# Second attention of a two-layer block: each row-maximum unit on two 32-row strips of TensorE

**Profiler page.** The page is one execution under the profiler, slowest core; times in us unless marked ns, Lnnn a source line. Parts: engine busy times, 40 slices in busy tenths (PEclk is TensorE's granted clock), DMA queues, the critical chain, the costliest instruction groups (busy, mean ns, idle before and its releaser), DMA issues.

```text
span 1849.6 us, 30683 instructions
## 1 busy us (share of the span) xinstructions
PE 1706.0 (92%) x10574; PEld 723.9 (39%) x10574; DVE 1363.6 (74%) x2397; ACT 1130.4 (61%) x2364; POOL 251.8 (14%) x337
## 2 busy tenths in 40 slices
PE   5599999999998897999789999999999999999888
PEld 3244444444444364665322222222232222222266
DVE  7678788788888164454798888888888888885287
ACT  4157676666665642333324777777777777777776
POOL 5100000002222236354610000000000000000010
PEclk9589999999999998999657999999999999999999
DMA  9445454423310011131331111111111111000000
GB/s 256 140 114 131 119 153 109 59 31 51 59 23 17 26 38 53 46 89 41 102 80 18 18 18 18 18 18 18 18 18 18 18 17 15 6 1 1 1 18 29
DMA packets 97576, 93.73 MB, mean 51 GB/s; under 512 B 47214, under 2 KB 75507, under 8 KB 95376
## 3 DMA queue, kind: packets, MB, share of 16 engines
q1 hardware_dynamic: 87360, 53.70, 16.7%
q0 software_dynamic: 9920, 37.87, 5.8%
q10 hardware_dynamic: 144, 0.20, 0.1%
HBM read 48.03 MB, written 40.86 MB: 48 GB/s over the span
## 4 chain that ended last, share of the span: by engine, by line
PE 73%; DVE 13%; issue 4%; ACT 4%; DMA 3%; POOL 2%; another core or an unknown queue 1%; SPq 0%; DVEq 0%; POOLq 0%; ACTq 0%
PE ps L866 20%; PE ps L850 18%; PE ps L817 16%; DVE rowmax L1505 8%; PE ps L1047 2%; PE ps L1027 2%; PE ps L1019 2%; PE ps L882 2%; PE ps L1037 2%; PE ps L1115 1%; PE ps L853 1%; ACT probs L1246 1%; PE ps L820 1%; DMA V<-v 1%; PE ps L757 1%
## 5 line engine op out<-in xcount | busy, mean ns | idle before, releaser
L1505 DVE TENSOR_REDUCE rowmax<-ps 128x1 f32<-128x1024 f32 (+7 forms) x1024 | 977.2, 988 | 217.4 <-PE ps L817 120.7
L1246 ACT ACTIVATE probs<-ps 128x512 f32<-128x512 f32 (+3 forms) x1280 | 604.8, 539 | 262.6 <-PE ps L853 125.6
L817 PE MATMUL ps<-K,Q 72*128 72x512 bf16 (+3 forms) x1792 | 534.3, 376 | 37.4 <-DVE rowmax L1505 14.5
L850 PE MATMUL ps<-Q,K 75*128 75x512 bf16 (+3 forms) x1792 | 555.2, 361 | 13.8 <-ACT probs L1246 6.7
L850 PEld LDWEIGHTS ps<-Q,K 75*128 75x128 bf16 x1792 | 167.7, 98 | 373.8 <-ACT probs L1246 130.0
L866 PE MATMUL ps<-probs,V 128*9 128x512 f32 (+3 forms) x2560 | 285.7, 536 | 0.0
L817 PEld LDWEIGHTS ps<-K,Q 72*128 72x128 bf16 x1792 | 158.9, 99 | 278.1 <-DVE rowmax L1505 86.8
L1246 ACT ACTIVATE wu<-ps 128x512 f32<-128x512 f32 x256 | 142.3, 611 | 41.9 <-PE ps L850 41.1
L1246 ACT ACTIVATE wg<-ps 128x512 f32<-128x512 f32 x256 | 144.0, 602 | 28.8 <-PE ps L850 27.0
L1756 DVE TENSOR_TENSOR Q<-ps,Q 128x352 f32<-128x352 f32 x78 | 40.9, 524 | 113.2 <-ACT Q L1293 76.6
L618 POOL TENSOR_SCALAR rtmp<-mv 128x4 f32<-128x4 f32 x8 | 1.6, 199 | 863.8 <-DVE mv L1421 863.8
(11 more groups left out here) (237 smaller groups left out, 1523.1 us busy)
## 6 DMA issues: line engine op xcount, KB each, us to landing
dispatch<-wg POOLq DMA_DIRECT2D x16, 1170.0 KB, 7.7
Q<-q_parts SPq DMA_DIRECT2D x288, 64.0 KB
K<-k_parts SPq DMA_DIRECT2D x144, 64.0 KB
Q<-dispatch SPq DMA_DIRECT2D x78, 65.0 KB
q_parts<-Q POOLq DMA_DIRECT2D x12, 384.0 KB, 4.0
probs<-returned SPq DMA_DIRECT2D x8, 512.0 KB, 3.9
V<-v SPq DMA_DIRECT2D x16, 144.0 KB
K<-k_parts SPq DMA_DIRECT2D x144, 16.0 KB
```

The source lines that it names most:

```text
L817: last = pe.matmul(buf[:, c:e], Q[0:CROSS, slot, j, i * P:(i + 1) * P], K[0:CROSS, slot, kj, c:e], start=True, stop=not diag)
L850: last = pe.matmul(ps[:, bank, c:HALF], K[0:KROWS, q, kj, t * P:(t + 1) * P], Q[0:KROWS, q, j, h * HALF + c:(h + 1) * HALF], start=True, s ...
L1246: act.activation(prob(l, 4 * m + j)[:, c:HALF], ps[:, B_BANKS[(4 * m + j) % 3], c:HALF], ACT.Exp, scale=SCALE).then_inc(sl["exp_done"], 1)
L1505: dve.tensor_reduce(rowmax[:, par, 8 * j + i:8 * j + i + 1], score_a(i % 2)[:, 0:hd.keys(i)], AX, ALU.max).then_inc(sl["max_done"], 1)
```

**Starting point.**

- runs, us: 1840.69, 1832.67, 1833.55; median 1833.55
- span of the profiled execution, us: 1849.6
- PE (TensorE matmul) busy: 1706.0 us, 92%, 10574 instructions
- DVE (VectorE) busy: 1363.6 us, 74%, 2397 instructions
- ACT (ScalarE) busy: 1130.4 us, 61%, 2364 instructions
- POOL (GpSimd) busy: 251.8 us, 14%, 337 instructions
- chain that ended last, by engine: PE 73%, DVE 13%, issue 4%, ACT 4%, DMA 3%
- largest lines of the chain: PV matmuls (L866) 20%, pass B (L850) 18%, pass A (L817) 16%, row maximum on DVE (L1505) 8%

**Task.**

```python
q = (x_norm @ w_q).reshape(b, n, N_HEADS, D_HEAD).transpose(0, 2, 1, 3) * rf
k = (x_norm @ w_k).reshape(b, n, KV_HEADS, D_HEAD).transpose(0, 2, 1, 3) * rf
q5 = q.reshape(b, reps, KV_HEADS, n, D_HEAD)
qkt = jnp.einsum('brkqa,bkca->brkqc', q5, k) / scale
attn = jax.nn.softmax(qkt, axis=-1)
s = jnp.einsum('brkqc,bkca->brkqa', attn, v)
```

**Change tried.** In the second attention (l == 1) a unit of pass A uses only the four largest part products, (0,0), (0,1), (1,0) and (1,1): 32 rows in place of 72. The maximum is only subtracted before Exp and divided out again, so it may be rounder than the scores. These four products lie in rows 0 to 31 of Q and K, and, by eight more loads for each group, in rows 96 to 127 as well (of K only keys 512 to 1023). The first 512 keys are multiplied on rows 0 to 31, the others on rows 96 to 127. The order of the products in the rows changes for both attentions; pass B keeps all nine. The order string of the second attention is another one.

```diff
+PRODUCTS = [(0, 0), (0, 1), (1, 0), (1, 1), (0, 2), (2, 0), (1, 2), (2, 1), (2, 2)]
+LANE = 4 * HD
+LANES = (0, 96)
...
-    "bbbbaabbpbabbabbbabbabpbabbabpbababbpbbaabbpbbababpbbababpbabbabpcbababpbabbabpbababbpbabbbtpnmsbbbaabbpbabbapbbbaappactn",
+    "bbbababbabbpabbabbapabbbapbbbaabbpbbaabbbpabbbapbaabbbpbbaabbpacbbbtbnpabbabbabpabbbabpbbaabbbpbbbaabpmsbbbapbbbaappcatn",
...
-QUAD_LOADS = 2 * SPL * SPL + 1
+QUAD_LOADS = (2 * SPL * SPL + 1, 2 * SPL * SPL + 2 * 4 + 1)
...
-                    for a in range(SPL):
+                    for n, (a, r) in enumerate(PRODUCTS):
...
+                        row, again = n * HD, LANES[1] + n * HD
+                        sp.dma_start(Q[row:row + HD, q, :, :], heads).then_inc(loaded[l][q], 16)
+                        sp.dma_start(K[row:row + HD, q, 0:keys.shape[1], :], keys).then_inc(loaded[l][q], 16)
+                        if l == 1 and again < P:
+                            sp.dma_start(Q[again:again + HD, q, :, :], heads).then_inc(loaded[l][q], 16)
+                            sp.dma_start(K[again:again + HD, q, 0:1, HALF:S], keys[:, :, HALF:S]).then_inc(loaded[l][q], 16)
...
                     w = hd.keys(i)
+                    if l == 1:
+                        for c, lane in zip((0, HALF), LANES):
+                            last = pe.matmul(buf[:, c:c + HALF], Q[lane:lane + LANE, slot, j, i * P:(i + 1) * P],
+                                             K[lane:lane + LANE, slot, kj, c:c + HALF], start=True, stop=True)
+                        last.then_inc(sl["scores"], 1)
+                        return
...
-                    pe.wait_ge(loaded[l][q], 16 * QUAD_LOADS * (b + 1))
+                    pe.wait_ge(loaded[l][q], 16 * QUAD_LOADS[l] * (b + 1))
```

More of the change, by code:

```diff
@@ L151 @@
     "bbbaabbabapababbabbbappabbababbabbabapbcabbabpbabababtppbnababbabbabbappababbababbabbpbmasbbbappcatn",
-    "bbbbaabbpbabbabbbabbabpbabbabpbababbpbbaabbpbbababpbbababpbabbabpcbababpbabbabpbababbpabbbtpnmsbbbaabbpbabbapbbbaappactn",
+    "bbbababbabbpabbabbapabbbapbbbaabbpbbaabbbpabbbapbaabbbpbbaabbpacbbbtbnpabbabbabpabbbabpbbaabbbpbbbaabpmsbbbapbbbaappcatn",
 ]
@@ L507, in load @@
                 def load(b, q):
-                    for a in range(SPL):
+                    for n, (a, r) in enumerate(PRODUCTS):
                         heads = q_parts[l][a, :, bass.ts(b, S)].rearrange("(h i) n -> i h n", i=HD)
                         heads = heads[:, 4 * q:4 * q + 4, :] if l == 0 else heads[:, q:H:KV, :]
[L513 to L519, removed]
+                        keys = k_parts[l][r, :, bass.ts(b, S)].rearrange("(h i) n -> i h n", i=HD)
+                        keys = keys[:, 4 * q:4 * q + 4, :] if l == 0 else keys[:, q:q + 1, :]
+                        row, again = n * HD, LANES[1] + n * HD
[4 more added lines that the diff above has]
+                            sp.dma_start(K[again:again + HD, q, 0:1, HALF:S], keys[:, :, HALF:S]).then_inc(loaded[l][q], 16)
                     w = (HD + 1) * (4 if l == 0 else 1)
```

**Effect.** The kernel now needs 2.6% less time.

| | before | after |
|---|---|---|
| median, us | 1833.16 | 1787.8 |
| lowest to highest, us (4 runs each) | 1832.67 to 1840.69 | 1780.33 to 1812.94 |
| ratio after / before, 95% interval | | 0.9735 [0.9702, 0.9768] |
| span of the profiled execution, us | 1849.6 | 1786.7 |

The changed kernel is 45 us faster by the medians. Measured once more on another chip beside 11 runs of the kernel before, the ratio was 0.9773 [0.9731, 0.9815]. The ratios leave out an execution that is over 1.5% above the fastest of the same kernel, here the one of 1812.94 us.

The account below looks back on a forecast made before the run. TensorE was taken to bound the second attention; per group 13.8 - 7.9 - 3.4 = 2.5 us saved, 37 us over 15 groups, with a few microseconds perhaps returned as waits, giving 1798 us, range 1762 to 1838.

Parts of the forecast that it names:

- TensorE bounds the stage: Second attention: TensorE sets the pace, busy 47.04 of 48 us; a group of 32 maximum units takes about 47.3 us.
- The two halves of a unit run side by side on two row strips: Maximum units of the second attention: halves overlap on two row strips, so 32 units cost 6.9 us instead of 13.8.
- The 0.03 us per unit: Maximum units on strips: a guessed extra for starting the second strip, bringing 32 units from 6.9 to 7.9 us.
- A change of shape: TensorE in the second attention: each change of the array's shape costs about 0.09 us; 38 more a group cost 3.4 us.
- The sum per group: Groups carrying maximum units: 13.8 - 7.9 - 3.4 = 2.5 us saved each, 37 us over 15 groups.
- VectorE and ScalarE would return a few microseconds as waits: Second attention after the change: both stand at some 40 of 45 us, close enough to give back a few microseconds.
- The 40 units ahead of the first pass B matmul gain nothing: Start of the second attention: the first 40 maximum units are paced by VectorE, so they gain nothing.
- The loads are free: Second attention: eight more loads per quad are far ahead of their use; no cost was put on them.
- The strongest way to slower: Second attention: strips do not overlap, only shape changes remain, 3.4 us x 15, about 1885 us; slower by over 0.5%: 0.14.
- Counting shape changes: Order of work in the second attention: 30 changes a group before, 68 with the new order, 83 with the old order.

**Why the prediction was right.**

I forecast 1798 us, 35 us less than before; measured were 1787.8, 45 us less. The mechanism was right. The gain of a steady group was put too low, by 1.07 us, and a loss of clock in the first group was not foreseen. The two errors have opposite signs, so part of the closeness of the number is luck.

TensorE bounds the stage: right. In 48 us of the second attention it was busy 47.04 us before and 47.33 after, and the group of 32 units went from 47.45 to 43.88 us.

The two halves of a unit run side by side on two row strips: right, and this is the main cause of the outcome. A unit took 0.43 us (two slots of 0.217); now its two matmuls start 2 to 5 ns apart and it takes one slot. That is 6.9 us a group. With both halves on one strip, and the rest as in the changed kernel, a group took 50.3 us where the clock was full, against 43.88. The 0.03 us per unit that I set aside for starting the second strip, 1.0 us a group, is not there. The Trainium skill, "TensorE: Matmul & The Clock Gate", section "Part 3: Packing small matmuls — row/col tiling", gives about 4 ns between the starts of matmuls on different strips; this trace agrees, with a median of 3 ns.

A change of shape, between the whole array, row strips and column strips, costs about 0.09 us: right in kind, 0.10 measured (three pass B matmuls take 0.75 us before a unit on strips, 0.65 before one on the whole array). The trace has the 30 and 68 changes a group that I counted; 38 more cost 3.8 us against 3.4 forecast. The Trainium skill, "TensorEngine Tiling (Array Packing)", section "Key Properties", says that a change of tiling mode drains TensorE; the trace agrees in that each change costs 0.10 us, and does not show what happens in it.

The sum per group: 6.9 less 3.8 is 3.1 us, and 3.57 was measured, against 2.5 forecast. The other 0.5 us are waits: summed from the starts of the matmuls, TensorE waited 1.5 us a group before and 1.0 after. The new order did not do it alone: with it and whole-array units TensorE still waited 1.5 us and a group took 47.45 us, no less than before.

VectorE and ScalarE would return a few microseconds as waits: this term had the wrong sign. VectorE rose from 39.67 to 42.42 busy us of 48 and entered the chain, but TensorE waited less, not more. The 14 groups after the first that carry maximum units gave 48.3 us, where 2.5 each make 35.

The 40 units ahead of the first pass B matmul gain nothing: nearly, they took 45.6 us for 47.6. The loads are free: right, the kernel before with the loads and the new row order alone had a ratio of 0.9994 [0.9973, 1.0016].

Not foreseen: the granted clock. After the experts stage it is at half, 1.2 GHz. In the kernel before it rose to 2.4 GHz 7 us behind the first pass B matmul, in the changed one 36 us behind it in one trace and 18 in another, so the first group took 58.5 and 50.4 us in place of 49.3. It thus lost 9.2 and 1.2 us, where 2.5 were to be gained. From the first maximum unit to the end the two traces gain 40.2 and 49.7 us, and the medians 45. The time of the changed kernel goes with its clock: of ten executions the shortest, 1780.33 us, had a mean granted clock of 0.951 and the longest, 1812.94, had 0.929, while eleven of the kernel before lay between 1827.21 and 1845.75 us at 0.947 to 0.956. That the others also lost it in the first group is likely but not shown, as only two were traced.

The strongest way to slower that I named, strips that do not overlap, at 1885 us, was priced without the clock. The kernel that has it (both halves on one strip) took 2181.3 us, ratio 1.1831, because the clock fell to half in the middle of the stage.

The clock is also what makes the new order necessary with the strips. Counting shape changes (I had 83 and 68; the trace has 82 and 68) priced the old order at 1.5 us a group over the new one. With strips and the old order the kernel took 1927.89 to 2137.09 us in four runs: 46.2 us a group at the full clock, but 68.3 where the clock was at half for 51 of them. Whether the changed kernel keeps its clock may thus be near an edge, and I did not see it. With serial halves in the new order the clock fell on 32 rows and held on 64 (ratios 1.1831 and 1.0315, both 50.3 us a group at the full clock; each was traced once, on different chips). So it was not TensorE's time in matmuls that decided: it was busy all along. Nor are the rows in use all of it: in a kernel whose 40 units ahead of the first group were on the whole array, with a third 72-row matmul after each, TensorE was busy there for 48.92 us of 52 and the clock stayed at half. The Trainium skill, "TensorE: Matmul & The Clock Gate", section "What's actually happening", has activity release the throttle and calls the full-clock state busy; read as busy time, that does not describe this trace.

Open: what lets the clock rise in the first group. Making TensorE busier ahead of it, with bf16 matmuls of 72 rows or fp32 ones of 128 rows whose result nobody reads, did not help while the first group's units were on strips (1800.36, 1811.86 and 1810.55 us, none faster than the changed kernel). With 16 of the first group's units on the whole array the rise came after 20 and 9 us, but the medians, 1790.52 and 1794.16, are no better than the 1789.77 of the changed kernel beside them. Also open is the variation of the time ahead of the second attention, 920.8 to 943.6 us.

**What to carry to other kernels.**

Two matmuls of at most 32 rows can be put on separate row strips and then cost one slot together, but each passage between strips and the whole array costs 0.10 us here, about half of a 512-column slot: count the passages in the order of the work, and put strip work in pairs or beside work that changes the shape anyway. Then look at the granted clock and not only at the busy share: in two kernels with 32-row strips the clock fell to half while the engine showed as busy, which cost far more than the strips bring. When a trick and a new order come together, time each alone: here the order alone brought nothing, the trick alone cost 5 to 16% in four runs, and both together gained 2.7%.

**What the hardware showed that I had not expected.**

- The clock fell to 0.50 in a stage in which PE was busy without a gap (85.00 us of 85 with serial 32-row halves, 47.00 of 47 with strips in the old order). With serial halves on 64 rows in place of 32, the same order and the same number of matmuls, but on another chip, it stayed at 1.00 from the second group on.
- The clock can stay at half through a dense stream of matmuls: 48.92 us of 52 busy with 72-row bf16 matmuls of one shape, 48.10 of 51 with strips and fp32 matmuls of 128 rows between them.
- At the half clock a stage with strips keeps it long: 36, 18, 27, 47, 68 and 68 us behind the first pass B matmul in traces with strips in the new order throughout the first group, 78 with the old order and 89 and 74 with serial halves on 32 and 64 rows, against 7, 8 and 15 in three kernels without. In the steady groups of the changed kernel the clock held, in both traces.
- The clock can fall and rise once in every group: with strips in the old order it was at half for 48 to 51 us and full for 17 between, in eight groups in a row, each of which took 65.5 or 68.3 us in place of 46.2.
- A change of shape costs the same 0.10 us, within 0.01, between the whole array and strips of 32 or of 64 rows; behind the column strips of PV it makes no difference whether strips or the whole array follow (0.98 us for eight records either way).
